# One first-sequence row per attention step, routing offsets in two steps, and the last low half on VectorE

## What was changed

Rows of the first sequence go one in each of the steps 1 to 13, and steps 10, 11 and 12 take a second one, whose ScalarE part stands ahead of the normalisation and whose GpSimd part stands ahead of the addition of the normalised row; before, steps 2 and 3 took two rows and steps 4 to 14 one. ScalarE's loop over the steps ends at step 10 and the others are written out. `full_tiles_first` is cut into `full_tiles` and `carried_tiles`, which stand in two steps, so the portions behind them move by a step; the experts of tiles move to step 14 and the product scales to step 15. The low half of the last even group of expert weights is made by VectorE (`last_even_lo`) instead of GpSimd, and TensorE's wait counts are set to that.

```diff
-        FIRST_ROWS = [(), (0,), (1, 2), (3, 4)] + [(i + 1,) if i < NT - 1 else () for i in range(4, NT + 4)]
+        FIRST_ROWS = [()] + [(j,) for j in (0, 1, 2, 3, 4, 5, 6, 7, 8, 10, 12, 14, 15)] + [()] * (NT - 10)
+        MORE_ROWS = {10: (9,), 11: (11,), 12: (13,)}
...
-        def full_tiles_first(dve, link, r):
+        def full_tiles(dve, link, r):
...
             link(nc.vector.scalar_tensor_tensor(own, own, 0.0, full, ALU.max, ALU.min))
+
+        def carried_tiles(dve, link, r):
+            R = routing[r > 0]
...
             link(nc.vector.tensor_tensor(rest, total, own, ALU.subtract))
...
-            def normalise(t, splits):
+            def normalise(t, splits, rows=()):
...
                 nc.gpsimd.tensor_scalar(y_shift, y_mv[:, 0:1], y_rstd[:, 0:1], -1.0, ALU.mult, ALU.mult).then_inc(s_yshift, 1)
+                for j in rows:
+                    first_rows(j)
                 pool.wait_ge(s_ynorm, t + 1)
...
             for i in range(NT):
-                normalise(NT + i, FIRST_SPLITS + 2 * (i + 2) if i < NT - 2 else None)
-                if i == NT - 3:
-                    split(FIRST_SPLITS + 2 * NT)
+                normalise(NT + i, FIRST_SPLITS + 2 * (i + 2) if i < NT - 2 else None, MORE_ROWS.get(i + 3, ()))
                 for j in FIRST_ROWS[i + 3]:
                     first_rows(j)
...
                     nc.scalar.activation(oT[:, 0, :], psum_o[:, 0:P], ACT.Copy, scale=O_SCALE).then_inc(s_o_hi, 1)
+                for j in more_rows:
+                    first_row_of(j)
                 if norm:
                     act.wait_ge(s_yshift, t - 2)
...
-                step(t0 + 3, 3, True, True, True, True, last, FIRST_ROWS[3] if last else ())
-                with act.Fori(4, NT - 1) as i:
-                    step(t0 + i, i, True, True, True, True, last, (i + 1,) if last else ())
-                step(t0 + NT - 1, NT - 1, True, True, True, True, last)
+                with act.Fori(3, 10) as i:
+                    step(t0 + i, i, True, True, True, True, last, (i - 1,) if last else ())
+                for i in range(10, NT):
+                    step(t0 + i, i, True, True, True, True, last, FIRST_ROWS[i] if last else (),
+                         more_rows=MORE_ROWS.get(i, ()) if last else ())
...
+            def last_even_lo():
+
+                n = NE * NG - SPLITS
+                dve.wait_ge(s_w_hi, NE * NG // SPLITS)
+                nc.vector.scalar_tensor_tensor(w_split[:, n * 2 * GROUP + GROUP : (n + 1) * 2 * GROUP], w_raw[:, n * GROUP : (n + 1) * GROUP],
+                                               scale_g[:, :, :].rearrange("p e g -> p (e g)")[:, n : n + 1],
+                                               w_split[:, n * 2 * GROUP : n * 2 * GROUP + GROUP], ALU.mult,
+                                               ALU.subtract).then_inc(s_w_lo_v, 1)
...
             step(NT + 4, True, True, True, True, False, 1)
-            expert_starts(dve, link, 0)
+            full_tiles(dve, link, 0)
             split_lo(odd(3))
             step(NT + 5, True, True, True, True, False, 2)
-            expert_rows_of_tiles(dve, link, 0)
+            carried_tiles(dve, link, 0)
             split_lo(odd(4))
             step(NT + 6, True, True, True, True, False, 3)
-            rows_of_tokens(dve, link, 0)
-            experts_of_tiles(dve, link, 0)
+            expert_rows_of_tiles(dve, link, 0)
             split_lo(odd(5))
             step(NT + 7, True, True, True, True, False, 4)
+            rows_of_tokens(dve, link, 0)
+            split_lo(odd(6))
+            step(NT + 8, True, True, True, True, False, 5)
...
-            for i in range(9, 13):
+            for i in range(10, 14):
                 step(NT + i, True, True, True, True, False, i - 3)
                 split_lo(odd(i - 1))
-                mark_lanes(first_hot_p, i - 9, 1)
-            step(NT + 13, True, True, True, True, False, 10)
-            product_scales()
-            split_lo(odd(12))
+                mark_lanes(first_hot_p, i - 10, 1)
             step(NT + 14, True, True, True, True, False, 11, read_tokens)
             row_indices(dve, link, 0)
+            experts_of_tiles(dve, link, 0)
             split_lo(odd(13))
             step(NT + 15, True, True, True, True, False, 12)
+            product_scales()
             split_lo(odd(14))
             step(2 * NT, False, True, True, True, False, NT - 3)
             split_lo(odd(15))
+            last_even_lo()
             split_lo(odd(NT))
             step(2 * NT + 1, False, False, True, True, False, NT - 2)
...
-            pe.wait_ge(s_w_lo, NE * NG // SPLITS)
-            pe.wait_ge(s_w_lo_v, NE * NG // SPLITS)
+            pe.wait_ge(s_w_lo, NE * NG // SPLITS - 1)
+            pe.wait_ge(s_w_lo_v, NE * NG // SPLITS + 1)
             inner(pe, 0, first_e, 0)
```

More of the change, by code:

```diff
@@ L510, in tiles_before @@
             link(ins)
-        def full_tiles_first(dve, link, r):
+        def full_tiles(dve, link, r):
             R = routing[r > 0]
             total, full, start, own, step, shift, tmp = (R.start_f[:, q, :] for q in range(7))
-            rest, rest_rows, rest_start, rest_end = (carried[:, q, :] for q in range(4))
             counted = tok_exp(R.sum)[:, NT - 1, :]
@@ L524, in full_tiles_first @@
             link(nc.vector.scalar_tensor_tensor(own, own, 0.0, full, ALU.max, ALU.min))
+        def carried_tiles(dve, link, r):
+            R = routing[r > 0]
+            total, full, start, own, step, shift, tmp = (R.start_f[:, q, :] for q in range(7))
+            rest, rest_rows, rest_start, rest_end = (carried[:, q, :] for q in range(4))
             link(nc.vector.tensor_tensor(rest, total, own, ALU.subtract))
@@ L579, in expert_starts @@
         def expert_starts(dve, link, r):
-            (rest_and_low_tiles_first if r == END else rest_tiles_first if r % B else full_tiles_first)(dve, link, r)
+            if r % B == 0:
+                full_tiles(dve, link, r)
+                carried_tiles(dve, link, r)
+            elif r == END:
+                rest_and_low_tiles_first(dve, link, r)
+            else:
+                rest_tiles_first(dve, link, r)
         def expert_rows_of_tiles(dve, link, r):
@@ L1017, in third_lo, with first_rows @@
                 nc.gpsimd.tensor_tensor(pT_third[:, 1, :], pT_whole[:, 0 : 4 * P], pT_third[:, 0, :], ALU.subtract).then_inc(s_p_lo_third, 1)
-            def normalise(t, splits):
+            def first_rows(j):
+                half = first_split[j % 2]
+                pool.wait_ge(s_first_row, j + 1)
+                if j > 1:
+                    pool.wait_ge(s_first_st[j % 2], 16 * (j // 2))
+                pool.sem_inc(s_held_p, 1)
+                nc.gpsimd.tensor_copy(half[:, 0:D], first_row).then_inc(s_first_hi, 1)
+                pool.wait_ge(s_first_hi, j + 1)
+                nc.gpsimd.tensor_tensor(half[:, D : 2 * D], first_row, half[:, 0:D], ALU.subtract).then_inc(s_first_step, 1)
+            def normalise(t, splits, rows=()):
                 i = t % NT
@@ L1041, in normalise @@
                     split(splits)
[L1043 to L1052, removed]
             def row_root(n, tiles):
@@ L1156, in first_row_of, with step @@
                                      scale=factor[:, 0, bass.ds(j, 1)]).then_inc(s_first_row, 1)
-            def step(t, i, new, turn, fin, norm, split, rows=(), routed=False):
+            def step(t, i, new, turn, fin, norm, split, rows=(), routed=False, more_rows=()):
                 if turn:
@@ L1611, in _ @@
             mark_tiles(first_hot_t, TILES)
-            split_lo(odd(6))
-            step(NT + 8, True, True, True, True, False, 5)
+            split_lo(odd(7))
+            step(NT + 9, True, True, True, True, False, 6)
             token_marks(dve, 0, first_hot_t, TILES)
-            split_lo(odd(7))
-            for i in range(9, 13):
+            split_lo(odd(8))
+            for i in range(10, 14):
                 step(NT + i, True, True, True, True, False, i - 3)
                 split_lo(odd(i - 1))
-                mark_lanes(first_hot_p, i - 9, 1)
-            step(NT + 13, True, True, True, True, False, 10)
-            product_scales()
-            split_lo(odd(12))
+                mark_lanes(first_hot_p, i - 10, 1)
             step(NT + 14, True, True, True, True, False, 11, read_tokens)
             row_indices(dve, link, 0)
+            experts_of_tiles(dve, link, 0)
             split_lo(odd(13))
             step(NT + 15, True, True, True, True, False, 12)
+            product_scales()
             split_lo(odd(14))
```

## The program it belongs to

```python
x = x + _layernorm(_L0_attn_ref(_layernorm(x), wq, wk, wv, wo))
x = x + _layernorm(_L0_ffn_ref(_layernorm(x), norm_w, router_w, w1, w3, w2))

# _L0_ffn_ref
for _ in range(2):
    z_norm = _rmsnorm(z, norm_w)
    scores = softmax(z_norm @ router_w)
    topk_vals, topk_idx = top_k(scores, 2)          # normalised to sum 1 -> cw
    mixed = sum(cw[:, e:e+1] * ((silu(z_norm @ w1[e]) * (z_norm @ w3[e])) @ w2[e]) for e in range(8))
    z = z + mixed
```

## Where the time went without the edit

| what | value |
|---|---|
| median of 3 runs | 1055.41 us (1054.48 to 1056.22) |
| profiled execution: its own time, its span | 1056.6 us, 1054.9 us |
| TensorE, VectorE, ScalarE, GpSimd busy | 94%, 66%, 53%, 53% of the span |
| chain that ended last, by engine | TensorE 76%, VectorE 14%, ScalarE 4%, issue 3%, GpSimd 2% |
| VectorE, offsets of the experts (L517 to L533), one portion | 256.45 to 259.59 us |
| VectorE, tile experts (L691 to L694), one portion | 274.75 to 275.63 us |
| VectorE, one low half (L1405), undisturbed | 0.75 us |
| GpSimd, one first row (L1050 and L1052) | 0.39 and 0.67 us |
| granted TensorE clock, 360 to 365 us and 368 to 372 us | 0.50 and 1.00 |
| twelve products of L915 in the chain, from 361.97 us and from 373.15 us | 4.69 and 2.61 us |

### One profiled run, no edit

The page is one execution under the profiler, slowest core; times in us unless marked ns, Lnnn a source line. Parts: engine busy times, 40 slices in busy tenths (PEclk is TensorE's granted clock), DMA queues, the critical chain, the costliest instruction groups (busy, mean ns, idle before and its releaser), DMA issues.

```text
span 1054.9 us, 22848 instructions
## 1 busy us (share of the span) xinstructions
PE 994.5 (94%) x7306; PEld 687.0 (65%) x7306; DVE 693.5 (66%) x1511; ACT 562.8 (53%) x1107; POOL 564.2 (53%) x742
## 2 busy tenths in 40 slices
PE   7999998989999799999999999999998999999991
PEld 5678786667878567665666755666755666666660
DVE  7889998998988445684434546635469433575557
ACT  4567676668888545433334566335575333333333
POOL 3335566767788764434444366444376444455435
PEclk9999999999999899999999999999999999999996
DMA  9910000000000234323336534447434433774563
GB/s 315 369 35 0 0 0 1 1 6 26 20 16 16 52 95 126 96 71 102 92 92 172 140 94 130 98 110 177 115 106 125 91 91 92 170 175 119 141 186 130
DMA packets 137497, 105.32 MB, mean 100 GB/s; under 512 B 84672, under 2 KB 124224, under 8 KB 137408
## 3 DMA queue, kind: packets, MB, share of 16 engines
q1 hardware_dynamic: 123776, 66.88, 24.4%
q0 software_dynamic: 13632, 37.24, 11.8%
HBM read 54.27 MB, written 31.20 MB: 81 GB/s over the span
## 4 chain that ended last, share of the span: by engine, by line
PE 76%; DVE 14%; ACT 4%; issue 3%; POOL 2%; DMA 1%; another core or an unknown queue 0%; ACTq 0%; DVEq 0%; POOLq 0%; SPq 0%
PE psum_s L915 32%; PE psum_o L2259 16%; PE psum_s L2248 6%; PE psum_s L1693 5%; PE psum_t L1688 4%; PE psum_o L1728 3%; PE psum_o L1733 3%; DVE arena L1449 2%; PE psum_t L749 2%; DVE arena L1429 1%; PE psum_s L1670 1%; ACT arena L1188 1%; PE psum_t L2223 1%; PE psum_o L1740 1%; DVE arena L1444 1%
## 5 line engine op out<-in xcount | busy, mean ns | idle before, releaser
L915 PE MATMUL psum_s<-w_all,arena 128*128 x1704 | 394.4, 381 | 4.1 <-POOL w_all L1007 2.0
L1903 POOL DMA_INDIRECT token_rows<-arena,result_row_of_row x142 | 147.4, 1038 | 300.4 <-ACT arena L2012 296.7
L915 PEld LDWEIGHTS psum_s<-w_all,arena 128*128 128x128 f16 x1704 | 158.5, 98 | 185.3 <-issue 11.6
L2259 PE MATMUL psum_o<-w_all,arena 128*128 x1704 | 209.3, 273 | 9.6 <-DVE arena L2187 9.4
L900 DVE SCALAR_TENSOR_TENSOR arena<-psum_s,gate_scale,arena 128x512 f32<-128x512 f32 x142 | 106.5, 750 | 162.5 <-ACT arena L894 85.1
L2259 PEld LDWEIGHTS psum_o<-w_all,arena 128*128 128x128 f16 x1704 | 165.0, 98 | 54.0 <-issue 14.8
L2187 DVE TENSOR_TENSOR arena<-psum_s,arena 128x512 f16<-128x512 f32 x142 | 97.8, 689 | 131.2 <-ACT arena L2005 109.3
L2012 ACT ACTIVATE arena<-psum_o 128x256 f32<-128x256 f32 x142 | 54.4, 383 | 218.8 <-PE psum_o L2259 215.7
L876 POOL DMA_INDIRECT arena<-sorted_rows,token_of_row x142 | 139.8, 984 | 45.3 <-issue 40.6
L894 ACT ACTIVATE arena<-psum_s,silu_scale 128x512 f32<-128x512 f32 x142 | 97.6, 687 | 107.9 <-issue 51.8
L2005 ACT ACTIVATE arena<-psum_s 128x512 f16<-128x512 f32 x142 | 84.7, 597 | 31.6 <-PE psum_s L2248 23.0
(11 more groups left out here) (320 smaller groups left out, 1336.3 us busy)
## 6 DMA issues: line engine op xcount, KB each, us to landing
arena<-token_rows SPq DMA_DIRECT2D x64, 256.0 KB, 3.8
w_all<-in_L_ffn_w SPq DMA_DIRECT2D x24, 512.0 KB, 10.3
sorted_rows<-w_all SPq DMA_DIRECT2D x24, 256.0 KB
out<-x_sb SPq DMA_DIRECT2D x7, 512.0 KB, 3.1
arena<-sorted_rows,token_of_row POOLq DMA_INDIRECT x142
arena<-arena SPq DMA_TRANSPOSE x142
token_rows<-arena,result_row_of_row POOLq DMA_INDIRECT x142
x_sb<-in_L_attn_x SPq DMA_DIRECT2D x1, 2048.0 KB, 15.0
```

The costliest lines, as they stand in the source:

```text
L915: last = nc.tensor.matmul(bank, e_xT[:, u, lx * DC + c, :], w_split[:, bass.ds(e * EW + at, FF)], start=(q == 0), stop=(q == 3 * DC - 1))
L1903: nc.gpsimd.indirect_dma_start(rows, bass.IndirectOffsetOnAxis(ap=targets[:, at : at + 1], axis=0), y_row[:, u, :], None).then_inc(s_sent[ ...
L2259: last = nc.tensor.matmul(psum_e, hT[:, lh, c, :], w_split[:, bass.ds(e * EW + at, D)], start=(q == 0), stop=(q == 3 * FC - 1))
```

## A guess before measuring

TensorE was to set undisturbed attention steps at 7.85 us, with VectorE's routing and GpSimd's split no longer holding them or the hand-over up; 1.4 + 1.1 + 3.1 + 1.0 - 1.0 = 5.6 us saved gave 1049.8 us, between 1046.8 and 1053.3.

## Measured

Run time stayed within half a per cent, down by 0.42%.

| kernel | median | ratio to the kernel before, 95% interval |
|---|---|---|
| before | 1054.95 us | |
| changed | 1050.88 us | 0.9958 (0.9947 to 0.9970) |

So the change saves 0.42% (0.30 to 0.53%), about 4.4 us. One of the eight executions of the changed kernel took 2397.96 us; it stands in the median above, while the ratio and the 4.4 us are of the seven others. Its lines are numbered anew: L1488 ends VectorE's maximum (L1465 before), L1713 opens TensorE's step (L1688), L1745 is the projection (L1720), L1166 ScalarE's first row (L1155), L1037 and L1039 GpSimd's first row (L1050 and L1052), L1063 the addition of the normalised row (L1039), L926 the first product of the experts (L915).

What follows compares the result with a forecast made beforehand.

Steps and rivals of the forecast that it cites:

- Its size was put at 3.1 us: Hand-over to the experts: GpSimd's last split with its wait leaves the chain to the last projection, 3.1 us gained.
- A gain of 1.0 us from a clock that would not fall at the hand-over: Hand-over: TensorE idles less, so the passage at half clock may shrink, 1.0 us gained.
- 1.4 for the offsets: Three attention steps with VectorE's routing: cutting the offsets and moving tile experts brings 24.99 us to 7.85 each, 1.4 us gained.
- 1.1 for the rows: One step earlier: with one row ScalarE's 2.49 us wait for GpSimd goes, VectorE's chain ends last, about 1.1 us gained.
- The step ahead of it, which the forecast said would stay: The two steps ahead of ScalarE's wait for GpSimd: already set by VectorE, so they stay, no gain.
- The loss from steps 10 to 12: Three steps with two rows: GpSimd idles only 0.68 us, a row costs about 1.15, ScalarE is held up; 1.0 us lost.
- The strongest way to the other side: Doubled rows make GpSimd and ScalarE set their steps, row stores delay the first gather: 1058 us; chance of slower 0.04.
- the expert passes hand every gain on: Expert passes behind the attention: they are TensorE's and pass the gain on; no size of its own.

Runs made afterwards that it cites:

- a second comparison: The changed kernel measured once more, without a further edit, against the kernel before: 1051.06 us, ratio 0.9970 (0.9956 to 0.9983).

## Looking back

### Why the prediction was right in the total and wrong in some terms

The forecast was 5.6 us saved; 4.4 us were measured (ratio 0.9958, interval 0.9947 to 0.9970) and 3.2 us in a second comparison (0.9970, 0.9956 to 0.9983). Each attention step ends in a projection on TensorE, and the starts of these projections cut the traces into stretches. From the projection of step 2 to the last one the changed kernel gained 3.85 us.

**The main cause is the hand-over to the experts.** In the kernel before GpSimd made the last even low half of the expert weights ahead of the first normalisation behind it, and the chain to the last projection went through both. With that low half moved to VectorE and nothing else changed, the kernel became 2.6 us faster (ratio 0.9975, 0.9966 to 0.9984), and the time from the projection of step 15 to the last projection fell from 16.01 to 13.61 us, as it does in the whole change (13.62 us). The other two parts without it leave that time at 16.00 and 15.99 us.

**Its size was put at 3.1 us and came out at 2.4 us.** The step that failed: the wait and work of the removed split, 3.1 us, were taken off GpSimd's chain as if what follows it kept its duration. VectorE makes its two low halves at that very moment, and beside them GpSimd's gather issue took 1.32 us instead of 1.07 and its next operation, on one element, 0.86 us instead of 0.34: 0.77 us together, about the shortfall of 0.7 us. With two more such VectorE instructions added, for which nothing waits, two further one-element operations of GpSimd went from 0.19 to 0.51 and 0.58 us and the last projection came 0.70 us later. The Trainium skill has this on its page "SBUF — State Buffer", section "Who interferes with whom": an instruction of VectorE with two inputs in SBUF contends with one of GpSimd that reads SBUF, over a shared port pair that is an exclusive lock. The trace agrees: the low half reads the raw weights and the high half, both in SBUF, and GpSimd's operation of 0.34 us took 0.86 us beside it and ended 0.1 us behind it.

**A gain of 1.0 us from a clock that would not fall at the hand-over was wrong in its reason and too large.** The passage at half clock there, where twelve products took 4.69 us instead of 2.61, was read as caused by TensorE's idle time there. With only the rows spread, and with only the offsets cut, the hand-over took as long as before (16.00 and 15.99 us), and the granted clock at it was 1.00. The timed executions say more. Of 40 of the kernel before, 18 have a mean granted clock of 0.984 to 0.987, as the profiled one with the passage has (0.987), and 22 of 0.988 to 0.992. Of 56 of the changed kernel, its parts and its variants, one lies as low (0.987). So low passages do become rarer with the change, but they do so with each of its three parts alone, also with the two that leave the hand-over as it was. Why is open, and so is where the clock fell in executions without a trace. The price is unsure as well. Up to the seventh set of twelve expert products the passage cost the profiled execution 1.6 us, but of 31 executions of the kernel before that were timed together the 15 of lower clock took 1055.1 us on average and the 16 others 1054.6 us, a difference within their scatter; half of it, some 0.3 us, is an estimate of what the change gained so. Each of the seven traces has an early low passage besides, near 195 us in four of them and near 224 us in three; it is in both kernels and no cost of the change.

**The attention steps up to step 8 were forecast at 2.5 us (1.4 for the offsets and 1.1 for the rows) and gave 2.55 us**, 50.06 to 47.51 us, but that the sum fits is luck. The offsets were to bring three steps from 24.99 us to TensorE's 7.85 each. That time was read between VectorE's maxima; TensorE's projections of steps 4 and 7 lay only 23.94 us apart, and from step 4 to step 8 the gain is 0.71 us (32.09 to 31.38), half of the 1.4. The step in which ScalarE waited for the first of two rows gave 1.28 us (9.12 to 7.84), near its 1.1. The step ahead of it, which the forecast said would stay, gave the rest: it went from 8.86 to 8.29 us, and to 8.36 and 8.41 us with the rows alone and the offsets alone. From step 3 to step 8 TensorE now sets the pace, at 7.84 us a step.

**The loss from steps 10 to 12, which take two rows each, was forecast at 1.0 us and measured at 1.09 us** (55.72 to 56.81 us between the projections of steps 8 and 15), but the reason given was incomplete: not the second row's own 1.1 us on GpSimd alone, but that row in a stretch in which VectorE's marks (comparisons of 1.4 us each, with two inputs in SBUF, that the routing needs) already hold GpSimd up. With two doubled steps, 5 and 6, in place of these three the stretch took 55.72 us again and the earlier one did not grow. So the place of the second rows decides. That it is the marks is argued from rows: in steps 5 and 6 GpSimd still waited 1.56 and 0.80 us for ScalarE ahead of the added rows, while beside a mark GpSimd's 0.34 us operation takes 2.1 us; there one row a step keeps the stretch at 55.72 us, and a second one found no idle time left.

The strongest way to the other side, the doubled rows and their stores holding up the first gather, did not come: at the hand-over the gather started 0.17 us after GpSimd's split ended. That the expert passes hand every gain on did not hold either: with the second rows in steps 5 and 6 the seventh set of expert products started 1.1 us sooner than in the changed kernel, and the spans of the two were the same within 0.1 us.

The sum with the measured sizes: 2.4 at the hand-over, 2.55 in the early steps, minus 1.09 in the doubled ones, 3.86 us, between the two measured differences of 4.4 and 3.2 us.

### What to carry to other kernels

When work moves from one engine to another, price what is left on the first engine as it runs beside the moved work, not as it ran before: here 0.8 us of 3.1 went that way. Before an idle passage at a low clock is counted as a gain, look whether it is there in a second trace that leaves the place alone, and in how many of the timed executions the mean granted clock is that low: here in 18 of 40. Read a step's time off the engine whose pace is to change (here TensorE's projections), not off another one that runs beside it. And cut traces at events that every variant has (here one projection a step): stretches showed parts of 0.6 to 1.8 us that the timed intervals, about 2 to 3.5 us wide, could not tell.

### What the runs showed of the hardware

A GpSimd operation on 128x1 elements, 0.34 us by itself, stood for 2.10 and 2.11 us where VectorE ran two instructions with two SBUF inputs back to back (1.44 and about 0.76 us), and ended within 0.1 us of the second one (in one case 296.98 against 296.93 us). The issue of an indirect DMA by GpSimd went from 1.07 to 1.32 us beside such instructions, and to 2.12 us beside two comparisons of 1.46 us each, as GpSimd's and VectorE's timelines of the kernel before show in the expert passes:

```profile
660.27 1.46 DVE L620 TENSOR_TENSOR arena<-tile_of_row,tile_numbers 128x1248 f16<-128x1248 f32 x1
660.46 2.12 POOL L1903 DMA_INDIRECT token_rows<-arena,result_row_of_row  x1 [1.20 <-ACT arena L2012]
661.76 1.46 DVE L629 TENSOR_TENSOR arena<-arena,token_numbers 128x1248 f16<-128x1248 f16 x1
```

TensorE's passages at the lower clock lay at different places in executions of kernels that do the same work there. The kernel before had them at 195 to 200 us and at the hand-over (granted clock 0.66 from 195 to 200 us and from 362 to 368 us), the changed kernel, up to 400 us, only at 222 to 230 us (0.78 and 0.79). TensorE idled ahead of both early places alike in the two kernels: 1.45 us near 194 us, and 2.71 and 2.72 us near 223 us.
